# Moving half of a node pass beside another stage: g1 in the first pass of a two-layer graph kernel, x1, norm, h and output beside the second layer at the edges

## The chip, the cores and the metric

The kernel runs on one core of one Trainium2 chip. The metric is the time of one execution on the device in microseconds. A difference is told as a ratio of the two times with its interval.

## What is computed

There are 100000 nodes with 64 features and 50000 edges (src, dst), sorted by dst. Cut to what matters:

```
h  = relu(layernorm(x))                       # first node pass
g  = relu(gcn(h, W1) + b1);  x1 = x + gcn(g, W2) + b2
     gcn(h, W)[d] = sum over edges s->d of (h W)[s] * dinv[s] * dinv[d]  +  (h W)[d] * dinv[d]^2
h  = relu(layernorm(x1))
att= sum(t_r * tanh(h_r + edge_attr))         # t_r, h_r: h of src and dst times the weight of the edge's relation
a  = softmax of att over the edges of one dst
nb = segment_sum(h[src] * a, dst)
out= x1 + leaky_relu((h + nb) @ res_w1.T) + leaky_relu((h * nb) @ res_w2.T)
```

A node without incoming edges has dinv = 1 and nb = 0, so for it g1 = relu(h W1 + b1) W2, x1 = x + g1 + b2 and out = x1 + leaky_relu(h res_w1.T). The kernel computes these values for every node in blocks, and then the values of nodes that are a destination again at the edges, overwriting the output rows of those nodes at the very end.

## The kernel before

The nodes lie in 49 blocks of 2048 rows, 16 rows to a partition: a tile of 128 x 1024 numbers, 512 KB. The edges lie in 28 groups of 14 columns, 392 edges to a partition; a group is a tile of 128 x 896. Five engines run straight programs that meet at semaphores; there is no planner around the change, the order of each engine's work is written out by hand in loops over blocks and groups. SyncE (SP) issues all plain transfers in one queue in order, and GpSimd (POOL) issues all gathers and scatters, one instruction for 128 rows.

The stages, in order of time:

1. Preparation: keys, degrees and places of the edges. GpSimd meanwhile gathers x of each edge's destination (`own`, 392 gathers, the first half of them each followed by a small pause, `gather_slowly`, L1309). A ring of 5 groups holds them; SP stores each group (`keep_own`), the first twelve before the first node pass, the others at turns that `own_after` (L1115) gives.
2. First node pass (`step_t`: VectorE L563, SP L1119, ScalarE L1412): load a block of x, subtract the mean, divide by the root of the variance, relu, and store the rows with two more words, the node's place and its dinv, into `node_rows`, 66 words a row.
3. Second node pass (`step_q`: VectorE L611, SP L1141, ScalarE L1477; TensorE's loop over half blocks with `q_turn` L1697, `q_hidden`, `q_output`, `q_h_turn`, `q_residual` L1727). It loads the normalised rows and x again, transposes (`q_turn`), multiplies by W1 and W2 to g1, adds x and b2 to x1 (`q_x1` L571), normalises x1 to h, and multiplies h by the residual weight for the node's output (`q_result` L605). It stores g1, h and the output. ScalarE empties the banks (`halves`, L1460): one copy of the transposed half, a relu over two banks, a copy of g1, a copy of transposed h and one of the residual product. `over_nodes` (L363) runs the two passes one behind the other on all engines.
4. First layer at the edges (`step_e`, L667): a scan along the edges of rows of `node_rows` that GpSimd gathers by source, then the two products for 14 edges a partition. The gathered rows lie in a ring of 10 groups (`near`); six of the ten lie where the first pass has its tiles, so gathers begin when all rows of the first pass are stored, and the first ten groups are gathered slowly.
5. Second layer at the edges (`step_d`, L797): the same scan over rows of g1 that GpSimd gathers from a table of nodes and edges, x1, its norm, and h at the edges; a few instructions of a sort by relation (`place`) stand at the end of each group.
6. Attention: h of the sources is gathered, the edges are scattered into slots sorted by relation, scores are made by relation and picked back.
7. Softmax, the last products, and the scatter of the results of the destinations.

Each engine takes its instructions strictly in order, so an instruction that waits holds all that stand behind it on its engine.

## Time and profile before

| what | value |
|---|---|
| median of 3 runs | 4788.72 us (4780.78 to 4802.85) |
| the profiled execution | 4803.21 us, its span 4801.5 us |
| granted TensorE clock, mean | 0.656 |
| busy: TensorE / VectorE / ScalarE / GpSimd | 1928.8 (40%) / 2695.9 (56%) / 1356.4 (28%) / 2656.9 us (55%) |
| chain that ended last, by engine | POOL 26%, DVE 21%, issue 17%, unknown 13%, PE 12%, DMA 6%, ACT 4% |
| transfers of one node block | x 512 KB, normalised rows stored 528 KB, read again 512 KB, g1, h and output 512 KB each |

No engine is busy for much more than half of the span, and the chain changes its engine from stage to stage. So the shares of the whole span say little; the profile has to be read stage by stage. In the rows below "idle before" in square brackets is the time that the engine stood still ahead of an instruction, with what released it; "issue" there means that nothing in the profile explains the wait.

### The profile page before, as it was taken

What the parts mean: (1) busy time and instruction counts of PE and PEld (TensorE: products, weight loads), DVE (VectorE), ACT (ScalarE), POOL (GpSimd) and SP (SyncE); (2) the same over time, 40 slices, a digit from 0 to 9 for tenths busy, and PEclk for the clock granted to TensorE, in tenths of its full rate; (3) what the DMA queues carried; (4) which work ended last, traced back from release to release, by engine and by line L of the source; (5) the groups of instructions that cost most, each with busy time, mean ns of one, the idle gap of its engine ahead of it and who ended that gap; (6) DMA issues with size and microseconds to landing.
All of it is one profiled execution on the core that took longest, in us unless ns stands there. A gap on an engine that the chain in (4) does not pass through costs nothing.

```text
span 4801.5 us, 38670 instructions
## 1 busy us (share of the span) xinstructions
PE 1928.8 (40%) x10654; PEld 1535.4 (32%) x10654; DVE 2695.9 (56%) x5055; ACT 1356.4 (28%) x2808; POOL 2656.9 (55%) x2705
## 2 busy tenths in 40 slices
PE   6500028888856530000000013440444267776663
PEld 2200016676634320000000013430333256665563
DVE  9966807778889846666623213541444246444432
ACT  0011205556533321111100111100210121387773
POOL 8877670500058867777677654337334410087786
PEclk9955558889867765555555556665666679566665
DMA  6565626767534333333222223212421232022110
GB/s 227 217 240 163 221 61 213 214 205 223 186 117 128 109 93 111 115 115 115 83 63 74 61 85 105 63 37 78 118 61 46 93 105 63 28 62 61 58 58 26
DMA packets 353879, 540.59 MB, mean 113 GB/s; under 512 B 207936, under 2 KB 220074, under 8 KB 353670
## 3 DMA queue, kind: packets, MB, share of 16 engines
q1 hardware_dynamic: 271910, 438.60, 28.1%
q0 software_dynamic: 81760, 99.52, 8.1%
q8 instruction: 93, 1.52, 0.1%
q14 instruction: 116, 0.95, 0.1%
HBM read 271.64 MB, written 270.30 MB: 113 GB/s over the span
## 4 chain that ended last, share of the span: by engine, by line
POOL 26%; DVE 21%; issue 17%; another core or an unknown queue 13%; PE 12%; DMA 6%; ACT 4%; SPq 1%; POOLq 0%; DVEq 0%; ACTq 0%
POOL arena L1304 14%; POOL work L1304 6%; POOL result L1299 5%; DMA work<-slot_rows 3%; DMA arena<-in_x 3%; PE banks L1843 2%; PE banks L1824 2%; PE banks L1852 2%; DVE t_stat L544 1%; DVE arena L546 1%; DVE arena L560 1%; PE banks L1716 1%; DVE t_stat L551 1%; PE banks L1903 1%
## 5 line engine op out<-in xcount | busy, mean ns | idle before, releaser
L1299 POOL DMA_INDIRECT slot_rows<-work,dsafe x392 | 394.3, 1006 | 601.1 <-ACT work L1566 439.8
L1299 POOL DMA_INDIRECT result<-work,outi x392 | 474.2, 1210 | 437.9 <-DVE work L1007 316.1
L1304 POOL DMA_INDIRECT arena<-input_and_place_by_node,src_i x252 | 297.9, 1182 | 474.3 <-DVE arena L678 393.2
L1304 POOL DMA_INDIRECT work<-in_x,dsafe x392 | 436.2, 1113 | 131.1 <-issue 83.8
L1304 POOL DMA_INDIRECT arena<-g_by_node_and_edge,m_idx x392 | 435.8, 1112 | 121.2 <-issue 119.2
L1304 POOL DMA_INDIRECT arena<-h_by_node_and_edge,m_idx x392 | 387.9, 990 | 119.5 <-issue 119.5
L603 DVE SCALAR_TENSOR_TENSOR work<-work 128x1024 f32<-128x1024 f32 (+1 forms) x77 | 116.6, 1515 | 325.2 <-issue 137.5
L1810 PE MATMUL banks<-ident,work 128*128 128x128 f32 x520 | 108.8, 347 | 451.0 <-DMA work<-slot_rows 299.1
L1304 POOL DMA_INDIRECT work<-input_and_place_by_node,src_i x140 | 173.4, 1238 | 191.0 <-issue 181.9
L1702 PE MATMUL banks<-ident,arena 128*128 128x128 f32 x392 | 70.4, 309 | 501.9 <-issue 425.8
L1843 PE MATMUL banks<-pos,ident 112*128 112x128 f32 (+1 forms) x784 | 177.9, 363 | 214.8 <-DVE spare L898 122.2
L1716 PEld LDWEIGHTS banks<-w_sb,work 128*128 128x128 f32 x1568 | 210.1, 214 | 99.3 <-issue 99.3
L1824 PE MATMUL banks<-work 128*128 x1040 | 197.4, 351 | 103.3 <-ACT work L1571 69.4
L1785 PE MATMUL banks<-last_run,carry 128*128 128x64 f32 x4 | 1.1, 362 | 577.9 <-DVE last_run L825 577.9
L1566 ACT COPY work<-work 128x896 f32<-128x896 f32 x28 | 47.7, 1702 | 652.3 <-DVE work L865 513.2
L1716 PE MATMUL banks<-w_sb,work 128*128 128x64 f32 x1568 | 224.9, 302 | 11.2 <-issue 11.2
L1810 PEld LDWEIGHTS banks<-ident,work 128*128 128x128 f32 x520 | 75.2, 176 | 472.4 <-DMA work<-slot_rows 260.8
L1914 PE MATMUL banks<-work,ident 128*128 128x65 f32 x784 | 169.1, 410 | 128.0 <-ACT work L1648 85.1
L1843 PEld LDWEIGHTS banks<-pos,ident 112*128 112x128 f32 (+1 forms) x784 | 136.5, 245 | 252.6 <-DVE spare L898 154.4
L1824 PEld LDWEIGHTS banks<-work 128*128 128x128 f32 x1040 | 175.4, 255 | 125.0 <-issue 123.8
L1702 PEld LDWEIGHTS banks<-ident,arena 128*128 128x128 f32 x392 | 51.7, 159 | 511.7 <-issue 446.3
L873 DVE TENSOR_TENSOR dsti<-banks,work 128x256 f32<-128x256 f32 x65 | 27.5, 424 | 320.2 <-remote 205.2
(329 smaller groups left out, 6470.4 us busy)
## 6 DMA issues: line engine op xcount, KB each, us to landing
slot_rows<-work SPq DMA_DIRECT2D x60, 832.0 KB
work<-slot_rows SPq DMA_DIRECT2D x130, 384.0 KB
arena<-in_x SPq DMA_DIRECT2D x96, 512.0 KB
input_and_place_by_node<-arena SPq DMA_DIRECT2D x49, 528.0 KB
arena<-input_and_place_by_node SPq DMA_DIRECT2D x49, 512.0 KB
g_by_node_and_edge<-arena SPq DMA_DIRECT2D x49, 512.0 KB
h_by_node_and_edge<-arena SPq DMA_DIRECT2D x49, 512.0 KB
arena<-x_of_destination SPq DMA_DIRECT2D x56, 448.0 KB, 3.2
```

The source lines that it names most:

```text
L544: ot.do(v.tensor_reduce(st[:, 0, :], cols(xin), AX.X, ALU.add))
L546: tt(cols(xin), cols(xin), wide(st[:, 1, :], CB), ALU.subtract).then_inc(T["centered"], 1)
L603: return stt(out=to, in0=of, scalar=0.01, in1=of, op0=ALU.mult, op1=ALU.max)
L1299: pool.indirect_dma_start(out=table[:, :], out_offset=bass.IndirectOffsetOnAxis(ap=idx, axis=0), in_=of, in_offset=None, bounds_check=boun ...
L1304: pool.indirect_dma_start(out=to, out_offset=None, in_=table[:, :], in_offset=bass.IndirectOffsetOnAxis(ap=idx, axis=0)).then_inc(signal, 16)
L1702: ins = transpose(bank(0)[:, k * P:(k + 1) * P], qh0[:, b % 3, half + k * P:half + (k + 1) * P], ident[:])
L1716: ins = matmul(bank(4 + n % 2)[:, k * D:(k + 1) * D], qhid[:, n % 2, at:at + P], w2_sb[:], start=True, stop=True)
L1810: ins = transpose(bank(j % 2)[:, k * P:(k + 1) * P], slot_w[:, j % SB, k, D:RW], ident[:])
L1824: ins = matmul(bank(2 + j % 3)[:, at], slot_ht[:, q, at], flat[:, w], start=True, stop=True)
L1843: ins = matmul(bank(6)[:, c * P:(c + 1) * P], ident[0:n, at:at + 1].to_broadcast([n, P]), lanes_t[0:n, :], start=True, stop=True)
L1852: ins = matmul(bank(5 + i % 2 * 2)[:, c * KH:c * KH + n], lane_hot[:, i % 2, c * P:(c + 1) * P], slot_score[k % 2][:, 0:n], start=True, st ...
L1914: ins = matmul(bank(7)[:, 0:DW], ident[:], fmask[:, k, :], start=g == 0 and k == 0, stop=False, skip_group_check=True)
```

## The change

The first node pass makes g1 as well. ScalarE copies the normalised rows out of the 66-word rows into a flat tile (`t_flat`) instead of SP loading them again; TensorE and ScalarE then run the W1 and W2 products three blocks behind, and SP stores g1 of block b-4 in step b. Of the old second pass x1, the norm, h and the output remain, with g1 and x loaded again. They are cut into 52 steps, which two functions hand out to the groups of the two edge layers:

```
+Q_STEPS = NB + 3
+Q_EARLY = 0
+        def beside_e(g):
+            return range(g * Q_EARLY // GE, (g + 1) * Q_EARLY // GE)
+        def beside_d(g):
+            late = Q_STEPS - Q_EARLY
+            return range(Q_EARLY + g * late // GE, Q_EARLY + (g + 1) * late // GE)
```

With Q_EARLY = 0 all steps stand beside the second layer, two in 24 groups and one in 4. VectorE takes them after `step_d`, ScalarE between the square and the root of its group, SP after the group's stores, and TensorE in a loop of their own.

```
             for g in range(GE):
                 step_d(g)
+                for k in beside_d(g):
+                    step_q(k)
...
+            def q_x1(b):
+                x1 = qx[:, b % QX]
                 dve.wait_ge(q_in[b % 3], 32 * (b // 3 + 1) + (16 if b == NB - 1 else 0))
+                link(tt(x1, qg1_in[:, b % 2], x1, ALU.add), Q["added"], b + 1)
+                tt(cols(x1), cols(x1), b2_over(CB), ALU.add).then_inc(Q["x1"], 1)
...
             def step_q(k):
+                if k < NB:
+                    q_x1(k)
+                if 1 <= k <= NB:
+                    q_variance(k - 1)
+                    q_h_rows(k - 1)
+                if k >= 3:
                     q_result(k - 3)
                 if k < NB:
                     q_centre(k)
...
+            def t_flat(b):
+                act.wait_ge(T["h"], 2 * (b + 1))
+                after(act, Q["turned"], 2 * (b - 2))
+                copy(cols(qh0[:, b % 3]), trows[:, b % 2, :, 0:D]).then_inc(T["flat"], 1)
...
+            for b in range(NB + 4):
+                step_t(b)
+                if b == 3:
+                    q_turned(0)
+                if b >= 3:
+                    halves(b - 3)
 
             def step_q(k):
+                if 0 <= k - 2 < NB:
+                    for n in (2 * k - 4, 2 * k - 3):
+                        q_h_turned(n)
+                    for n in (2 * k - 4, 2 * k - 3):
+                        q_o_rows(n)
+                if 1 <= k <= NB:
+                    q_root(k - 1)
...
                 activation(dsq, dxc, ACT.Square).then_inc(S["square"], 1)
+                for k in beside_d(g):
+                    step_q(k)
+                    if k < NB:
+                        q_square(k)
                 act.wait_ge(S["var"], GE + g + 1)
```

In SP's first pass the turns of `own_after` become 7 + 5 (g - 12) // 2 instead of 10 + 7 (g - 12) // 2. GpSimd begins the gathers of neighbours when all rows of the first pass are stored and copied flat. The first edge layer uses one bank for both its transposes and one pair of banks for both its hidden products, since the residual products now use banks 4 and 5 and h's transposes bank 1. The memset of the relation weights and their two loads move from ahead of the second layer to behind it, because the node steps' tiles lie in that space, and the waits for all node stores move with them.

## Rows read from the trace of the kernel before

**Rows 1.** Windows: length; busy PE, PEld, DVE, ACT, POOL; clock, DMA share, GB/s.

```profile
231.00:597.00 366.00, 0.00 (x0) 0.00 (x0) 260.86 (x398) 62.34 (x98) 275.60 (x318) 0.50 0.64 207
597.00:725.00 128.00, 33.84 (x112) 22.46 (x112) 8.29 (x11) 10.68 (x14) 94.74 (x174) 0.50 0.28 63
725.00:1339.00 614.00, 524.23 (x3416) 415.04 (x3416) 497.77 (x626) 356.35 (x574) 71.50 (x112) 0.89 0.67 208
1339.00:1608.00 269.00, 157.22 (x817) 110.83 (x817) 255.76 (x345) 99.02 (x158) 207.10 (x156) 0.73 0.39 122
1804.00:2373.00 569.00, 0.69 (x2) 0.50 (x2) 395.48 (x552) 96.01 (x112) 425.62 (x382) 0.50 0.37 112
```

**Rows 2.** Timeline of VectorE, L678, first and last of four.

```profile
1694.15 1.69 DVE L678 TENSOR_TENSOR arena<-arena 128x896 f32<-128x896 f32 x1 [8.43 <-DMA arena<-input_and_place_by_node,src_i]
...
1757.78 1.67 DVE L678 TENSOR_TENSOR arena<-work 128x896 f32<-128x896 f32 x1 [8.49 <-DMA work<-input_and_place_by_node,src_i]
```

**Rows 3.** Timeline of SP's transfers, first node pass: start, duration.

```profile
279.76 0.43 SPq L1080 DMA_DIRECT2D arena<-in_x  x1
...
436.75 0.32 SPq L1080 DMA_DIRECT2D input_and_place_by_node<-arena  x1
...
446.55 0.32 SPq L1080 DMA_DIRECT2D input_and_place_by_node<-arena  x1
...
565.15 0.32 SPq L1080 DMA_DIRECT2D input_and_place_by_node<-arena  x1
...
570.58 0.32 SPq L1080 DMA_DIRECT2D input_and_place_by_node<-arena  x1
```

**Rows 4.** Timeline of TensorE near 635.

```profile
635.65 0.27 PE L1716 MATMUL banks<-w_sb,work 128*128 128x64 f32 x1 [1.16 <-issue]
637.06 0.47 PE L1716 MATMUL banks<-w_sb,work 128*128 128x64 f32 x1 [1.14 <-issue]
```

**Rows 5.** Lines of GpSimd, 500 to 597: count, busy, mean, idle before.

```profile
L1304 POOL DMA_INDIRECT work<-in_x,dsafe x66 | 69.7, 1056 | 33.5 <-issue 19.6 <-DMA x_of_destination<-work 13.9
```

**Rows 6.** Lines of ScalarE.

```profile
L1431 ACT ACTIVATE work<-banks,b_sb 128x1024 f32<-128x1024 f32 x98 | 110.1, 1123 | 45.0 <-remote 22.4 <-PE banks L1709 20.5 <-issue 1.7
...
L1438 ACT COPY arena<-banks 128x512 f32<-128x512 f32 x98 | 56.7, 579 | 110.3 <-PE banks L1716 47.1 <-remote 40.2 <-issue 23.0
...
L1564 ACT COPY work<-arena 128x896 f32<-128x896 f32 x28 | 26.1, 932 | 199.2 <-DMA slot_rows<-work,dsafe 157.8 <-DMA arena<-h_by_node_and_edge,m_idx 41.5
```

**Rows 7.** Timeline of TensorE in the second node pass.

```profile
1025.03 1.06 PE L1724 MATMUL banks<-ident,arena 128*128 128x128 f32 x4
1025.89 1.92 PE L1732 MATMUL banks<-res_sb,work 128*128 128x128 f32 x8
1027.59 0.77 PE L1702 MATMUL banks<-ident,arena 128*128 128x128 f32 x4
...
1031.18 0.61 PE L1724 MATMUL banks<-ident,arena 128*128 128x128 f32 x4
1031.63 1.06 PE L1732 MATMUL banks<-res_sb,work 128*128 128x128 f32 x8
1032.52 0.60 PE L1702 MATMUL banks<-ident,arena 128*128 128x128 f32 x4
```

**Rows 8.** Timeline of VectorE at both ends of the second layer.

```profile
1779.56 3.47 DVE L720 MEMSET work<- 128x4096 f32 x1 [0.84 <-issue]
...
1803.56 2.16 DVE L803 TENSOR_TENSOR_SCAN arena<-arena 128x960 f32<-128x960 f32 x1 [19.27 <-ACT arena L1537]
...
2371.51 1.67 DVE L859 TENSOR_TENSOR work<-work,ends 128x896 f32<-128x896 f32 x1 [7.82 <-DMA h_last<-h_by_node_and_edge,last_i]
...
2373.27 2.16 DVE L865 TENSOR_TENSOR_SCAN work<-work 128x960 f32<-128x960 f32 x1
```

**Rows 9.** Lines of VectorE in the second node pass.

```profile
L609 DVE TENSOR_TENSOR work<-arena,work 128x1024 f32<-128x1024 f32 x49 | 60.0, 1225 | 1.7
...
L590 DVE TENSOR_REDUCE q_stat<-arena 128x16 f32<-128x1024 f32 x49 | 59.3, 1211 | 0.4 <-ACT arena L1458 0.4
```

More of the change, by code:

```diff
@@ L326, in build @@
         consts, prep, prep_pe, prep_act = sem("pool_steps"), sem("prep_steps"), sem("prep_products"), sem("prep_roots")
-        T = sems("t", "steps centered square var std h")
+        T = sems("t", "steps centered square var std h flat")
         t_in, t_out = ring("t_x_loaded", 3), ring("t_rows_stored")
@@ L556, in t_rows @@
                 after(dve, t_out[b % 2], 16 * (b // 2))
+                after(dve, T["flat"], b - 1)
                 v.tensor_copy(trows[:, b % 2, :, D:TW], mv[:, b * CB:(b + 1) * CB, :]).then_inc(T["h"], 1)
@@ L719, in _ @@
             od = oe
-            od.did(v.memset(rel_sb, 0.0))
             od.did(v.memset(erun[:, 1], 0.0))
             od.wait()
-            at_step["zero"] = od.n
             def sort_starts(k):
@@ L847, in _ @@
             all_landed(dve, d_h, EDGE_ROWS)
-            dve.wait_ge(zeroed, 16 * ZN)
+            nodes_done(dve)
             oc = oe
+            oc.do(v.memset(rel_sb, 0.0))
+            at_step["zero"] = oc.n
             oc.did(v.memset(by_feature(pmat)[:, :, GT:SC], 0.0))
@@ L1190, in _ @@
                     keep_g1(g - 1)
+                for k in beside_e(g):
+                    step_q(k)
             keep_g1(GE - 1)
@@ L1436, in q_g1_rows @@
                 after(act, q_g1[b % 2], 16 * (b // 2))
-                after(act, Q["added"], n - 3)
                 copy(qg1[:, b % 2, at], bank(4 + n % 2)).then_inc(Q["g1"], 1)
@@ L1448, in q_o_rows @@
                 after(act, Q["out"], b - 1)
-                copy(qlk[:, b % 2, at], bank(6 + n % 2)).then_inc(Q["os"], 1)
+                copy(qlk[:, b % 2, at], bank(4 + n % 2)).then_inc(Q["os"], 1)
             def q_root(b):
@@ L1498, in e_turned @@
                 after(act, S["h"], 2 * g + c - 1)
-                copy(eat[:, c * MM:c * MM + w], bank(c)[:, 0:w]).then_inc(S["at"], 1)
+                copy(eat[:, c * MM:c * MM + w], bank(0)[:, 0:w]).then_inc(S["at"], 1)
             def e_hidden(g, c):
@@ L1519, in _ @@
                     e_square(g + 1)
+                for k in beside_e(g):
+                    step_q(k)
                 e_turned(g, 0)
@@ L1523, in _ @@
                 e_hidden(g, 1)
+                for k in beside_e(g):
+                    if k < NB:
+                        q_square(k)
             act.wait_ge(fix["pe"], 2)
-            copy(fix_t[0:D, :], bank(1)[0:D, 0:P]).then_inc(fix["act"], 1)
+            copy(fix_t[0:D, :], bank(0)[0:D, P:2 * P]).then_inc(fix["act"], 1)
             act.wait_ge(fix["pe"], 3)
@@ L1698, in q_turn @@
                 b, half = n // 2, n % 2 * MM
-                pe.wait_ge(q_in[b % 3], 32 * (b // 3 + 1) + (16 if b == NB - 1 else 0))
+                pe.wait_ge(T["flat"], b + 1)
                 after(pe, Q["at"], n)
@@ L1731, in q_residual @@
                     at = slice(k * P, (k + 1) * P)
-                    ins = matmul(bank(6 + n % 2)[:, at], qht[:, n % 2, at], res1_sb[:], start=True, stop=True)
+                    ins = matmul(bank(4 + n % 2)[:, at], qht[:, n % 2, at], res1_sb[:], start=True, stop=True)
                 ins.then_inc(Q["o"], 1)
             q_turn(0)
-            for n in range(QN + 6):
+            for n in range(QN + 1):
                 if n + 1 < QN:
@@ L1758, in e_hidden @@
                 pe.wait_ge(S["at"], 2 * g + c + 1)
-                after(pe, S["relu"], 2 * g + c - 1)
+                after(pe, S["relu"], 2 * g + c)
                 at = slice(c * MM, c * MM + w)
-                matmul(bank(2 + 2 * c)[:, 0:w], w1_sb[0:D, :], eat[0:D, at], start=True, stop=True)
-                matmul(bank(3 + 2 * c)[:, 0:w], w1_sb[D:P, :], eat[D:P, at], start=True, stop=True).then_inc(S["h"], 1)
+                matmul(bank(2)[:, 0:w], w1_sb[0:D, :], eat[0:D, at], start=True, stop=True)
+                matmul(bank(3)[:, 0:w], w1_sb[D:P, :], eat[D:P, at], start=True, stop=True).then_inc(S["h"], 1)
             def e_output(g, c):
@@ L1773, in _ @@
             for g in range(GE):
+                for k in beside_e(g):
+                    step_q(k)
                 pe.wait_ge(S["a"], g + 1)
@@ L1789, in _ @@
             pe.wait_ge(fix["ve"], at_step["fix a"])
-            transpose(bank(1)[0:D, 0:P], fix_two[:, 0:D], ident[:]).then_inc(fix["pe"], 1)
+            transpose(bank(0)[0:D, P:2 * P], fix_two[:, 0:D], ident[:]).then_inc(fix["pe"], 1)
             pe.wait_ge(fix["act"], 1)
@@ L1802, in _ @@
             relation_totals(0)
+            for k in range(Q_EARLY, Q_STEPS):
+                step_q(k)
+            pe.wait_ge(Q["os"], QN)
             carried(0, D, 1)
```

150 lines of the change are left out of this document (65 added, 85 removed).

## The prediction

> **What bounds the kernel now.** I read the windows by stage first, then the queue of transfers in the first node pass, then single instructions of each stage. In the windows [rows 1] the reader sees five stages with five limits. In 231 to 597 (first node pass, 49 blocks) no matmul runs, and VectorE is busy 261 of 366 us. 597 to 1339 is the second node pass, with TensorE at 524 of 614 us in its body and a granted clock of 0.89. The first layer at the edges fills VectorE until 1608 (256 of 269 us). The second layer at the edges, 1804 to 2373, has VectorE busy only 395 of 569 us while GpSimd issues 382 of its 392 gathers there; TensorE does nothing (0.7 us) and has clock 0.50, its lower level. The change empties the 742 us of the second node pass into the first pass and into those idle 174 us of VectorE.
>
> Two things lie under this. First, of the 392 neighbour gathers 84 were issued in 597 to 725 and 56 in the next window (112 instructions, each second a pause) [rows 1], so 140 lay ready when the first layer began. Once that lead is used up, VectorE idles 8.4 us a group for the next rows [rows 2]: three groups take 63.6 us, so 14 gathers need 21.2 us, against some 13 us of VectorE work. Second, there are stretches in which every engine crawls while GpSimd issues gathers back to back. In the first pass the stores of two blocks are 5.43 us apart at 565, but 9.80 at 437 [rows 3]; at 635 matmuls of one sequence that wait for nothing ("issue") start 1.4 us apart [rows 4]; and in 597 to 725 VectorE works for 8 us only and TensorE does 112 products [rows 1], of some 72 a block (3528 in 49 blocks). The stretch in the first pass lasts until about 500, where GpSimd has to wait 13.9 us for a stored group [rows 5].
>
> **The first pass, with g1 in it.** Per block ScalarE now has root and square (62.3 us / 49 = 1.27 [rows 1]), the flat copy, and from the second pass two relus (1.12) and four copies of 128x512 (0.58) [rows 6]. The flat copy is not in the trace: L1564 moves 896 elements in 64-wide pieces in 0.93 us [rows 6], which for 1024 makes 1.07. The far ends are 0.58 (half its width) and 2 us (twice L1564); I take 1.07. Sum: 1.27 + 1.07 + 2.25 + 2.32 = 6.9 us. TensorE: a half block of the second pass takes 4.93 us from transpose to transpose at full level (2.4 GHz), of which 1.34 belong to the h part that leaves [rows 7]; so 3.6, or 7.2 a block. Neither hides the other wholly: while ScalarE does g1 copy, root, flat, square and the next copy (0.58 + 2.34 + 0.58 = 3.5 us), TensorE has one half in hand; its next transpose waits for that copy and its next first product for the relu behind it (another 1.1). Walking through gives 7.8 us a round. At the lower level (1.2 GHz) products take 1.75 times as long (1.06 against 0.61, 1.92 against 1.06 [rows 7]) and a round is about 13. The second pass had 0.89 with loads that TensorE waited for; the new one waits for none, so I take 8.6. VectorE (5.43 us a block [rows 3]) and the DMA (512, 528 and 512 KB a block, 180 GB/s, against 208 [rows 1]) hide under it.
>
> The queue is free for block 2 at 280 [rows 3]. 51 rounds of 8.6 are 439; the first three run without products at 5.4 (-9): 710. A stretch comes on top. GpSimd may be five groups ahead of what is stored, and groups are now stored every 2.5 rounds (21 us, before 3.5 of 5.43 = 19), so it meets its wait about as early. I take 55 us, in which one round passes instead of six: 45 us, bounds 0 and 120 (some 134 us, as from 366 to 500, at 80 a block, the 1.6 blocks of 597 to 725). Last g1 at 755, where the second pass ended at 1339: -584.
>
> **The first layer at the edges.** Now its gathers can start only when all node rows are stored, about two rounds before the last g1: 736. All 392 lie in front of it. 28 x 21.2 = 594; the 140 slow ones have a pause each, 0 to 12 us more; I take 600 (from below 530, at 1.35 a gather as in 500 to 597 [rows 5], without VectorE in the way). Last rows at 1336, and from there to the first scan of the second layer 45.8 us as before (1757.78 to 1803.56 [rows 2, 8]): 1382. From g1 to this scan it is 627 us, before 464: +163. The edges' bank changes (one bank for both transposes, two for the hidden product) add perhaps 2 us to a chain that has 8 us of gather wait over it: 0; without this cover 28 x 2.
>
> **The second layer, with the node steps.** VectorE has its 395.5 us [rows 1] and what the second pass gave it, 8.3 + 497.8 = 506.1 [rows 1], less 0.3 us a block because x1 is added in two 1024-wide instructions (1.23 each [rows 9]) in place of four: 491. It does nothing like that in 569 us, so VectorE becomes the bound and the gathers (392 x 1.4) hide. Gaps between linked instructions: 3%, as in the filled part of the first layer, 27. Tail wait for h_last 7.8 [rows 8]. Together 921.
>
> Then the waits of the order written out. 52 steps on 28 groups: 24 groups have two, 4 have one. After centring block k VectorE has x1 of the next (2 x 1.23) and the reduction of its squares (1.21 [rows 9]), with a small instruction 3.9 us, until it needs the root of k. ScalarE gets to that root only behind square (1.27 with the root), a copy of 0.58, TensorE's second transpose 1.06, two residual products of 1.92 and a copy of 0.58: 7.4 us at the lower level. So 3.5 us late in each second step of a group. In the first step VectorE has a place round ahead of x1: between 0 and 3.5 late, I take 1.7. 24 x 3.5 + 28 x 1.7 = 132, less the steps at both ends: 120. At full level (0.61, 1.06) 33. TensorE's granted clock is 0.50 in this stage [rows 1], so I price by the lower level. Sum 1041; first scan of the next stage at 2423, before 2373.3 [rows 8]: +50.
>
> Small ones: rel_sb's memset (3.47 us) goes behind the second layer, under the 7.8 us wait for h_last [rows 8]; uncovered it costs its 3.5. Its two loads go on SP behind the first h load and ahead of the second, which VectorE needs while gathers still run; uncovered at most their 1 MB at 208 GB/s, 5 us. The last result waits once more for the residual, 5 us. I leave both at 0.
>
> **Sum.** -584 + 163 + (1041 - 570) = +50. The profiled execution took 4803.2 (span 4801.5), so 4853 by it; it lies 14.5 above the median of 4788.7, for which I say 4840. Runs shown spread by 22 us; 0.5% (24 us) is about what can be told from no change.
>
> **Weighed against the skill.** Matmuls that wait for nothing stood 1.4 us apart beside gathers [rows 4]. The Trainium skill, "Runtime: NRT & Kernel Launch", section "Instruction fetch mechanics", says that each sequencer fetches its next page of instructions on its own while it executes, and that this is mostly hidden. By that rule the new pass would have no such stretch and the sum would be 45 us less, which is the first rival below; the rows of this kernel are against it.
>
> **Rivals.**
> No stretch: stored groups hold GpSimd back so early that nothing crawls. For it: from 500 to 597 blocks pass at 5.43 beside gathers. Against it: two stretches in 450 us. -45: 4795, no change. 15%.
> Faster, by TensorE's answer in the second layer: if it comes at full level, or ScalarE gets to the root before VectorE needs it, 120 falls to 33. -87: 4753. It decides from the point where waits are under some 70 us in all. For it: 0.73 in the first layer [rows 1], where products also come group by group. Against it: 0.50 in this stage. 18%.
> Far slower, the first pass starved: its TensorE stream is as dense as that of 597 to 725. The stretch is 120 in place of 45: +75, 4915; with a second one of half that length 4955. Against it: GpSimd has to wait once its five groups are full. 12%.
> Forecast 45% (own range 4800 to 4900); 10% for something else, such as the first layer not bound by gathers (530 in place of 600: 4770). That the change fails to do what it says I leave out: no step stands beside the first layer, as Q_EARLY is 0, and all 52 are handed out beside the second.
>
> Slower is 0.38 of the forecast's 0.45, all of the starved case, a few of each other: 0.58. Same 0.18. Faster, mostly the full-level case, part of the no-stretch one and of the rest: 0.24. Range 4715 (no stretch and full level together come to 4708) to 4945.
>
> **What will show it.** Last g1 stored near 755 with rounds of 8 to 9 us; VectorE idle 8 us a group through the whole first layer, 28 times, on neighbour rows; the second layer some 1040 us long, VectorE over 85% busy, its waits on ScalarE's root (L1454's successor), and none of ScalarE on gathers; later stages as before. I'm wrong if the first layer takes under 560 us, if the second takes under 960, or if the first pass ends after 850.

## The result and the profile after

The changed kernel takes 5025.1 us (median of 9 runs, 5006.5 to 5050.3), the kernel before 4792.4 (10 runs): a ratio of 1.0484, interval 1.0461 to 1.0508. Medians here are over all executions of a kernel, while ratios leave out its profiled execution and those over 1.5% above its fastest, so a ratio can differ from that of the medians. The forecast was slower, at 4840, with a range up to 4945. The sign held; the loss is some 230 us by 50. The profiled execution of the changed kernel took 5021.2 us, and the sum of the prediction, taken against the profiled execution of before, was 4853: 168 us are to be found.

The windows of the changed kernel, cut where its stages end (last g1 made, first scan of the second layer, first scan of the next stage); columns as in [rows 1]:

```profile
231.00:858.00 627.00, 434.90 (x2352) 310.29 (x2352) 272.62 (x396) 306.51 (x440) 302.52 (x372) 0.72 0.49 167
858.00:1481.00 623.00, 334.64 (x1215) 235.01 (x1215) 365.32 (x495) 148.75 (x230) 476.73 (x503) 0.50 0.30 90
1481.00:2603.00 1122.00, 256.64 (x1178) 228.62 (x1178) 887.34 (x1094) 266.52 (x406) 405.95 (x385) 0.55 0.46 147
2603.00:5019.00 2416.00, 986.68 (x5115) 875.73 (x5115) 940.24 (x2491) 681.60 (x1778) 1252.91 (x1172) 0.63 0.23 67
```

| stage | forecast | measured | missed by |
|---|---|---|---|
| last g1 made at | 755 | 858 | +103 |
| from there to the first scan of the second layer | 627 | 623 | -4 |
| second layer | 1041 | 1122 | +81 |
| all behind it | 2428 as before | 2416 | -12 |

So two stages hold the whole miss. The first pass, seen in shorter windows:

```profile
300.00:310.00 10.00, 9.61 (x67) 6.96 (x67) 5.54 (x8) 5.29 (x8) 8.04 (x15) 0.99 0.40 130
310.00:380.00 70.00, 16.02 (x57) 11.08 (x58) 5.90 (x9) 9.71 (x15) 47.42 (x54) 0.53 0.18 53
380.00:430.00 50.00, 48.68 (x198) 33.70 (x195) 22.75 (x34) 25.90 (x38) 15.10 (x15) 0.57 0.46 156
430.00:460.00 30.00, 28.09 (x196) 20.41 (x195) 21.66 (x31) 23.01 (x34) 20.08 (x18) 1.00 0.76 248
460.00:500.00 40.00, 18.40 (x72) 12.56 (x71) 10.69 (x15) 11.62 (x17) 23.07 (x23) 0.55 0.32 100
690.00:835.00 145.00, 136.58 (x946) 99.51 (x945) 90.83 (x133) 115.05 (x168) 24.92 (x30) 1.00 0.62 214
```

The pass has a good start (67 products in 10 us), then a stretch of 70 us with 57 products; then 50 us in which TensorE is busy without a break (48.7 of 50) and yet does only 198 products, as the granted clock is 0.57; then full level (2.4 GHz), then the next stretch. (A stretch, here and below, is a time in which TensorE does few products and the engines behind it stand still with it.) Only from 690 on, when GpSimd has no more than 30 instructions in 145 us, does the pass run undisturbed: 946 products. The stores of g1 are 7.3 us apart there, and 12.9 us apart at the lower level (1.2 GHz). How one stretch looks from inside, by the timeline of TensorE and ScalarE:

```profile
342.94 0.26 PE L1746 MATMUL banks<-w_sb,work 128*128 128x64 f32 x1 [1.14 <-issue]
343.66 0.47 PE L1746 MATMUL banks<-w_sb,work 128*128 128x64 f32 x1 [0.45 <-issue]
345.77 0.26 PE L1746 MATMUL banks<-w_sb,work 128*128 128x64 f32 x1 [1.64 <-issue]
362.58 0.58 ACT L1458 COPY arena<-banks 128x512 f32<-128x512 f32 x1 [26.28 <-remote]
```

The products are those of [rows 4] again, with nothing to wait for and over a microsecond apart; ScalarE's copy of the finished bank comes after 26 us of standing still. When ScalarE or VectorE is released, it does its next few instructions at the usual pace. GpSimd's own timeline beside such a stretch, one gather every 1.25 us:

```profile
471.40 0.94 POOL L1316 DMA_INDIRECT work<-in_x,dsafe  x1 [0.30 <-issue]
472.65 0.94 POOL L1316 DMA_INDIRECT work<-in_x,dsafe  x1 [0.30 <-issue]
473.90 0.94 POOL L1316 DMA_INDIRECT work<-in_x,dsafe  x1 [0.30 <-issue]
```

VectorE in the two layers, by lines (busy, mean ns, idle before with what ended it), first layer above, second below. The first two are the wait for neighbour rows that [rows 2] shows, 196 us in 27 groups; the third is the wait for ScalarE's root:

```profile
L685 DVE TENSOR_TENSOR arena<-arena 128x896 f32<-128x896 f32 x17 | 28.8, 1692 | 110.5 <-DMA arena<-input_and_place_by_node,src_i 110.5
L685 DVE TENSOR_TENSOR arena<-work 128x896 f32<-128x896 f32 x10 | 16.9, 1693 | 85.8 <-DMA work<-input_and_place_by_node,src_i 85.8
...
L607 DVE RECIPROCAL q_stat<-q_stat 128x16 f32<-128x16 f32 x49 | 12.4, 253 | 198.2 <-ACT q_stat L1474 154.8 <-issue 43.4
```

And four of the 49 waits of that last line, by the timeline:

```profile
1566.09 0.25 DVE L607 RECIPROCAL q_stat<-q_stat 128x16 f32<-128x16 f32 x1 [33.76 <-issue]
...
1618.69 0.25 DVE L607 RECIPROCAL q_stat<-q_stat 128x16 f32<-128x16 f32 x1 [30.74 <-ACT q_stat L1474]
...
1632.17 0.25 DVE L607 RECIPROCAL q_stat<-q_stat 128x16 f32<-128x16 f32 x1 [3.25 <-ACT q_stat L1474]
...
1697.24 0.25 DVE L607 RECIPROCAL q_stat<-q_stat 128x16 f32<-128x16 f32 x1 [2.89 <-ACT q_stat L1474]
```

The first two are 64.5 us together and belong to a stretch at the head of the second layer, where GpSimd issues 89 instructions in 119 us. The other 47 are 133.7 us, 2.8 us each.

### The profile page after: what moved, and what is told of

The parts are those of the page before. It is cut to its first block, busy times and chain, and to the rows that moved or that the text cites. A ratio compares the mean times of both kernels' runs of the same rounds, so it can differ in the third digit from the quotient of the medians.

```text
span 5019.5 us, 38620 instructions
## 1 busy us (share of the span) xinstructions
PE 2159.2 (43%) x10654; PEld 1703.1 (34%) x10654; DVE 2691.3 (54%) x4957; ACT 1406.1 (28%) x2857; POOL 2628.7 (52%) x2705
## 3 DMA queue, kind: packets, MB, share of 16 engines
q1 hardware_dynamic: 177830, 438.60, 26.1%
## 4 chain that ended last, share of the span: by engine, by line
POOL 22%; issue 20%; DVE 19%; PE 16%; another core or an unknown queue 12%; ACT 6%; DMA 3%; POOLq 0%; SPq 0%; DVEq 0%; ACTq 0%
POOL work L1316 7%; POOL arena L1316 7%; POOL result L1311 6%; PE banks L1746 3%; DMA work<-slot_rows 3%; PE banks L1882 2%; PE banks L1762 2%; PE banks L1891 2%; PE banks L1863 2%; PE banks L1738 2%; DVE tmp_b L758 1%; DVE arena L614 1%; DVE work L620 1%; DVE q_stat L594 1%
## 5 line engine op out<-in xcount | busy, mean ns | idle before, releaser
L1316 POOL DMA_INDIRECT arena<-g_by_node_and_edge,m_idx x392 | 412.7, 1053 | 523.0 <-ACT arena L1563 407.3
L1316 POOL DMA_INDIRECT work<-in_x,dsafe x392 | 431.9, 1102 | 249.5 <-DMA x_of_destination<-work 135.3
L1754 PE MATMUL banks<-ident,work 128*128 128x128 f32 x392 | 99.7, 404 | 863.7 <-issue 359.5
L1754 PEld LDWEIGHTS banks<-ident,work 128*128 128x128 f32 x392 | 64.6, 202 | 891.1 <-issue 602.5
L1849 PE MATMUL banks<-ident,work 128*128 128x128 f32 x520 | 110.9, 353 | 443.2 <-DMA work<-slot_rows 264.5
L1746 PEld LDWEIGHTS banks<-w_sb,work 128*128 128x128 f32 x1568 | 227.3, 230 | 106.7 <-issue 104.3
L1746 PE MATMUL banks<-w_sb,work 128*128 128x64 f32 x1568 | 242.1, 318 | 10.5 <-issue 8.3
L1849 PEld LDWEIGHTS banks<-ident,work 128*128 128x128 f32 x520 | 76.3, 179 | 464.8 <-DMA work<-slot_rows 285.5
L1953 PEld LDWEIGHTS banks<-work,ident 128*128 128x128 f32 x784 | 165.8, 325 | 127.3 <-ACT work L1678 64.4
L918 DVE SCALAR_TENSOR_TENSOR spare<-pos,src_i,banks 128x144 f16<-128x144 f16 (+1 forms) x392 | 139.3, 355 | 112.0 <-remote 51.9
L614 DVE SCALAR_TENSOR_TENSOR work<-work 128x1792 f32<-128x1792 f32 x28 | 56.8, 2027 | 255.8 <-ACT work L1655 137.7
```

Of the source, the lines that this page charges most:

```text
L614: return stt(out=to, in0=of, scalar=0.01, in1=of, op0=ALU.mult, op1=ALU.max)
L918: stt(out=picked[:, 0:n], in0=tile_no[:, 0:n], scalar=tile_of[:, t:t + 1], in1=bank(5 + i % 2 * 2)[:, c * KH:c * KH + n], op0=ALU.is_equal ...
L1316: pool.indirect_dma_start(out=to, out_offset=None, in_=table[:, :], in_offset=bass.IndirectOffsetOnAxis(ap=idx, axis=0)).then_inc(signal, 16)
L1746: ins = matmul(bank(4 + n % 2)[:, k * D:(k + 1) * D], qhid[:, n % 2, at:at + P], w2_sb[:], start=True, stop=True)
L1754: ins = transpose(bank(1)[:, k * P:(k + 1) * P], qh[:, b % 2, half + k * P:half + (k + 1) * P], ident[:])
L1849: ins = transpose(bank(j % 2)[:, k * P:(k + 1) * P], slot_w[:, j % SB, k, D:RW], ident[:])
```

## The experiments

The first question was whether the stretches come from the gathers or from TensorE's own stream; the second what the order of ScalarE's work costs; the third whether a better place for the node steps exists. Each chip ran the kernel before as well, and ratios are taken against that. In the stage columns of the table at the end of this section stand the profiled executions, one for each kernel.

**Gathers with one pause.**

```
-  (gather_slowly if g < GE // 2 else gather)(own[...
+  gather_slowly(own[...
```

> The changed kernel with the small pause behind every gather of the destinations' x, not only behind the first half (1.39 us a gather as from 232 to 300, before 1.25). Theory gathers: the stretches of the first pass (310 to 380, 460 to 500, 560 to 570, 668 to 680) and the lower clock after each come from gathers issued back to back; without them every round takes the 7.3 us of 720 to 818, the last g1 is made near 680 instead of 835, and the time is 4870 us (4840 to 4900). Rival TensorE: the lower level belongs to the pass's own stream of products; rounds stay a mix of 7.3 and 12.9 us, only the stall time goes, last g1 near 780, time 4970. Rival pacing: the gathers, now later, end behind the pass and hold up the neighbour rows; time 5025 or more.

Measured: 4973.5 us, ratio 1.0448 (1.0419 to 1.0478), by 1.0484. The last g1 came at 815, and stretches stood at 340 to 400, 460 to 480 and 600 to 630. None of the three answers written down came true, and the pause was too small to test the theory: in its timeline two gathers are 1.34 us apart where nothing else runs, by 1.25, and not the 1.39 that I had counted on from windows in which VectorE held gathers up.

**ScalarE's root first.**

```
             def step_q(k):
+                if 1 <= k <= NB:
+                    q_root(k - 1)
                 if 0 <= k - 2 < NB:
                     ...
-                if 1 <= k <= NB:
-                    q_root(k - 1)
```

> The changed kernel with ScalarE's root of a node block moved ahead of the four copies of the block before in each node step beside the second layer. Theory order: VectorE's 198 us of waits ahead of its reciprocal (L607) come from those copies and TensorE's products between them; they fall under 25 us, the second layer goes from 1122 to about 940 us, and the time is 4840 us (4820 to 4870). Rival lateness moves on: the square of the next block, which now stands alone behind the copies, and the result's wait for the residual copies take their place; the second layer stays over 1040 us and the time over 4940.

Measured: 4836.0 us, ratio 1.0104 (1.0065 to 1.0143). The second layer took 979 us by 1122. VectorE's longest waits there:

```profile
DVE estat L799 <- ACT estat L1581: 29.3, 3, 26.1
DVE arena L810 <- issue: 25.3, 2, 23.7
DVE q_stat L607 <- ACT q_stat L1474: 13.2, 47, 0.3
```

The columns are the sum, the number of waits and the longest. The 47 ordinary waits are 0.3 us each. The 23.7 us of the second line end at the first scan, so they lie ahead of the stage. What is left in it is one wait of 26.1 us at another instruction, the stretch again, which the new order doesn't touch: with smaller stops beside it, that is why the stage is 979 us and not the 940 expected. The rival, lateness moving on to the square or the result, falls.

**20 of 52 steps beside the first layer.**

```
-Q_EARLY = 0
+Q_EARLY = 20
```

> The changed kernel with 20 of its 52 node steps handed out beside the first layer (Q_EARLY = 20). Theory idle: that layer waits for gathers some 7 us a group, 196 us in all, and takes 20 steps of 8.5 us for nothing; the second layer loses 20 x 10.6 = 212 us; time 4815 us (4790 to 4850). Rival contention: a fuller VectorE stretches the gathers (1.72 us each where it was full in the kernel before, 1.51 where it waited), 392 x 0.21 = 82 us on the first layer; time 4895. Rival waits: ScalarE's root stands behind copies there too and the chain through the banks adds 4 us a step; no gain beyond 100 us, time 4930 or more.

Measured: 4687.9 us, ratio 0.9868 (0.9818 to 0.9918), 1.3% below the kernel before. By stages of its profile: first layer 650 by 623, second 853 by 1122, and the first pass, whose code is the same, ends at 743 by 858. So 115 of the 337 us that this run has over the changed kernel are not the edit's doing. The edit itself cost 27 us in the first layer, where theory idle had no cost and rival contention 82 us, and gave back 269 us in the second, by 212 expected. The pass has one stretch, from 403 to 463, and behind it a granted clock of 0.93 and then 0.98. Its windows inside that stretch and outside:

```profile
420.00:440.00 20.00, 0.79 (x3) 0.58 (x2) 0.00 (x0) 0.00 (x0) 15.12 (x17) 0.50 0.14 26
540.00:560.00 20.00, 18.61 (x128) 13.17 (x126) 14.76 (x22) 15.65 (x24) 16.03 (x14) 1.00 0.82 266
```

Inside, VectorE stands still and GpSimd starts 17 instructions in 20 us; outside, VectorE is busy and it is 14, 1.43 us each, because some gathers take longer beside VectorE:

```profile
544.52 0.94 POOL L1316 DMA_INDIRECT work<-in_x,dsafe  x1 [0.30 <-issue]
545.77 1.60 POOL L1316 DMA_INDIRECT work<-in_x,dsafe  x1 [0.31 <-issue]
...
550.20 1.77 POOL L1316 DMA_INDIRECT work<-in_x,dsafe  x1 [0.31 <-issue]
```

So the pass seems to have two ways to run. At full speed VectorE's work would hold the gathers to a pace that does no harm; once it stands still, they come faster and would keep it standing. This loop is argued from the two windows, and no run shows it by itself. As the same code runs either way, a single profile of this pass is a draw.

**Four pauses from the thirteenth group on.**

```
-                pool.memset(pause[:], 0.0).then_inc(consts, 1)
-                pool.wait_ge(consts, next(rests))
+                for _ in range(times):
+                    pool.memset(pause[:], 0.0).then_inc(consts, 1)
+                    pool.wait_ge(consts, next(rests))
...
+                    gather_slowly(own[...], ..., 1 if g < 12 else 4)
```

> The changed kernel with four small pauses behind each gather of the destinations' x from the thirteenth group on, where one pause had moved a gather only from 1.25 to 1.29 us beside an idle VectorE. Theory backlog: in a stretch gathers are issued every 1.25 us, faster than some 1.41 us that the queue takes for one, so it lasts until GpSimd is held by a group not yet stored; at 1.5 us or more no backlog can form, all rounds take 7.3 us, the last g1 is made near 715, and the time is 100 us below the changed kernel's, 4920 where the kernel before takes 4790 (ratio 1.027). Rival TensorE: the stretches and the lower clock come from the pass's own products and instructions; the pass still ends between 780 and 840 (ratio 1.045). Rival pacing: the gathers end after the pass, which costs the neighbour rows as much as the pass gains (ratio 1.045, with the pass at 715).

Measured: 4932.3 us, ratio 1.0347 (1.0310 to 1.0384). Gathers are 1.81 us apart:

```profile
408.39 0.95 POOL L1316 DMA_INDIRECT work<-in_x,dsafe  x1 [0.27 <-POOL pause L1325]
409.34 0.59 POOL L1325 MEMSET pause<- 128x2 f32 x4
410.20 1.08 POOL L1316 DMA_INDIRECT work<-in_x,dsafe  x1 [0.27 <-POOL pause L1325]
```

In 300 to 775 TensorE's waits that nothing in the profile explains add up to 0.3 us, by 35 in the changed kernel in 300 to 835: no stretch. But SP now waits for the late groups, and the blocks' loads and the stores of g1 behind them: TensorE stands still for 57.9 us in seven waits for ScalarE, and the pass ends at 788. The products of this window took 406 us at a granted clock of 0.80, by 336 in the run without late gathers below, so the lower level cost more here than the waits, without any stretch. The time lies between the 1.027 of theory backlog and the 1.045 of rival pacing: theory backlog is right that slower gathers take the stretches away and wrong that all rounds then run at 7.3 us, and rival pacing has part of the time. An end at 788 is also what rival TensorE said, but its stretches are gone.

**The same gathers, TensorE's code moved.**

```
+            for _ in range(37):
+                transpose(bank(7)[:, 0:P], ident[:], ident[:])
```

> The changed kernel with 37 idle transposes at the head of TensorE's first pass, while it waits for the first block: nothing but the place of its later instructions moves. Theory placement: the stretches begin where TensorE's instructions have to come in at a bad moment, so the pass ends elsewhere, by 30 us or more, and stably so (ratio 1.02 or 1.06). Theory backlog alone: where the gathers stand as before, the pass ends within 25 us of 815 and the ratio stays 1.043 to 1.053.

Measured: 4952.6 us, ratio 1.0395 (1.0340 to 1.0451), its runs between 4897 and 4973; the profiled execution took 4897 and has its last g1 at 746:

```profile
300.00:375.00 75.00, 14.43 (x69) 10.33 (x68) 5.65 (x8) 6.56 (x10) 54.48 (x68) 0.57 0.17 39
375.00:730.00 355.00, 329.07 (x2246) 237.76 (x2247) 245.66 (x351) 286.11 (x418) 192.98 (x168) 0.99 0.72 236
```

One stretch at the start, then none in 355 us with the same gathers. Neither theory is borne out as written: the pass ended elsewhere, as placement wants, but not stably so. The run says that it takes little to tip the pass from one way to the other.

**No late gathers at all.**

```
-            for g in range(GE):
+            for g in range(OWN_EARLY):
                 after(pool, own_kept[g % OWN], 16 * (g // OWN))
...
+                if g < OWN_EARLY:
+                    sp.wait_ge(own_got[g % OWN], 16 * GT * (g // OWN + 1))
```

> The changed kernel without the gathers of the last 16 of 28 groups of the destinations' x (left out; their groups are stored as they lie, so the edges' values are wrong). Theory backlog: with no gather beside TensorE there is no stretch and no fall of the clock; rounds of 7.3 us from 300 on, the last g1 at 665 to 690, the neighbour rows start that much earlier: 145 us less than the changed kernel, ratio 1.015 to 1.025, and its spread below 30 us. Rival TensorE: stretches come from the pass's own instructions; the pass ends past 740.

The last 16 groups are not gathered, so the values at the edges are wrong, and the run only prices those gathers. Measured: 4832.5 us, ratio 1.0071 (1.0046 to 1.0096); that is 193 us less than the changed kernel, where 145 were expected. The pass in one window:

```profile
300.00:655.00 355.00, 335.96 (x2320) 243.76 (x2320) 245.82 (x359) 291.21 (x425) 10.05 (x18) 1.00 0.64 225
```

The clock is 1.00 throughout, TensorE busy 336 of 355 us, the stores of g1 7.3 us apart from the first to the last. The last g1 is at 680, and 25 of the last 40 us are a stretch beside the first neighbour gathers. This is the price of gathers beside the pass: 858 - 680 = 178 us in the changed kernel. Between 300 and 838 TensorE stood still there for 111 us (538 - 427 busy) by 19, and its products took 427 us by 336, at a granted clock of 0.75 by 1.00. Rival TensorE falls: the stretches don't come without gathers.

**Two pauses, and a group stored every 3 rounds.**

```
-                return [g for g in range(OWN_EARLY, GE) if 7 + 5 * (g - OWN_EARLY) // 2 == turn]
+                return [g for g in range(OWN_EARLY, GE) if 7 + 3 * (g - OWN_EARLY) == turn]
...
+                    gather_slowly(own[...], ..., 1 if g < 12 else 2)
```

> The changed kernel with two pauses behind each gather of the destinations' x from the thirteenth group on (1.46 us by 1.29 for one and 1.81 for four), and a group stored every 3 rounds instead of every 2.5, so that SP never waits for it. Theory backlog: no stretch and no wait for a group: the last g1 at 670 to 720 in every run, 100 to 140 us less, ratio 1.02 to 1.03. Rival pacing as with four pauses: rounds of 9 us held by the gathers, pass to 760, ratio 1.035. Rival threshold: 1.46 is still too fast, stretches stay, ratio over 1.04.

Measured: 4894.4 us, ratio 1.0216 (1.0164 to 1.0267), last g1 at 755. Gathers are 1.5 us apart, no stop of TensorE is longer than 2.3 us, and yet:

```profile
300.00:728.00 428.00, 395.66 (x2312) 282.85 (x2310) 247.12 (x361) 295.79 (x426) 269.64 (x645) 0.85 0.61 203
```

Stops cost 32 us, but the products take 396 us by the 336 of the run without late gathers: some rounds still ran at the lower level. Pacing gives back 103 of the 178 us. The ratio is the one of theory backlog, the pass is not: its 755 lies behind the 670 to 720 expected.

**A shorter lead.**

```
-                after(pool, own_kept[g % OWN], 16 * (g // OWN))
+                if g >= 2:
+                    pool.wait_ge(own_kept[(g - 2) % OWN], 16 * ((g - 2) // OWN + 1))
```

> The changed kernel with GpSimd at most two groups of the destinations' x ahead of what is stored, by 5. Theory lead: a stretch feeds itself (VectorE stands still, so gathers go every 1.25 us) and ends only when GpSimd has to wait for a stored group; with two groups of lead (at most 28 gathers, 35 us) none is longer than 35 us by 70 before, fewer rounds run at the lower clock behind them, and the last g1 is made near 750; ratio 1.025 to 1.04. Rival frequency: stretches come as often as GpSimd is let go, shorter but more, and the pass ends at 800 or later; ratio 1.045 or more.

Measured: 5000.5 us, ratio 1.0438 (1.0403 to 1.0473), last g1 at 838. Theory lead holds for the length (the longest stop of TensorE is 6.8 us by 28.5) and fails for the time: stretches come back as often as GpSimd is let go, and the clock in 300 to 812 is 0.73, by 0.74 in the changed kernel. Rival frequency stands.

**The kernel before, with its two stretches paced.** One pause behind all gathers of x of the destinations:

> The kernel before with the small pause behind every gather of the destinations' x. Theory gathers: the stretch from 366 to 500 in its first pass goes (14 blocks of 9.8 us become 5.4, 60 us), while the one at 597 to 725, beside the gathers of neighbours, stays; these begin as early as before or up to 50 us sooner; time 4735 us (4720 to 4780). Rival TensorE or pacing: nothing to gain, as no product runs in that pass; time 4780 to 4800.

Measured: 4765.8 us by 4764.6, ratio 1.0010 (0.9983 to 1.0037). The first pass ended at 545 instead of 597 with VectorE busy 19.5 of every 20 us, so even one pause was enough where no product runs; but the second pass then crawled from 545 to 720. The gain went into the next stretch.

Four pauses behind the first 140 neighbour gathers instead:

> The kernel before with four pauses instead of one behind each of the first 140 gathers of neighbours, which stand beside its second node pass. Theory backlog: the stretch from 597 to 725, in which 1.6 blocks pass, goes; the second node pass runs at 12 us a block from the start and ends near 1205 instead of 1339; the 140 rows are there by 870, so the first layer is no longer: 130 us less, ratio 0.965 to 0.98. Rival TensorE: the second pass has its slow start whatever the gathers do; ratio 0.995 to 1.005. Rival pacing: slower gathers reach into the first layer and take the gain back; the pass ends early and the ratio is 0.99 or more.

Measured: 4690.9 us, ratio 0.9792 (0.9770 to 0.9815). The window that in [rows 1] has 112 products:

```profile
597.00:725.00 128.00, 108.17 (x741) 81.94 (x742) 96.81 (x123) 76.82 (x120) 100.38 (x301) 0.94 0.79 228
```

That is 741 products, at a granted clock of 0.94. Both together:

> The kernel before with one pause behind all gathers of the destinations' x and four behind the first 140 of the neighbours. The first alone ended the first node pass 52 us earlier (545 by 597) and gained nothing, as the stretch beside the second pass ended at 720 all the same; with that one gone as well, theory backlog keeps both gains: 100 us of the second and some 50 of the first, ratio 0.965 to 0.972. Rival: something behind them sets the end, 0.977 or more.

Measured: 4694.3 us, ratio 0.9798 (0.9765 to 0.9830), no more than the second alone: a slow start of the second pass, 83 products in 545 to 610, took the first pass's gain.

**Versions put together.** ScalarE's root first and 28 steps beside the first layer, without and with the four pauses:

> The changed kernel with ScalarE's root first and 28 of 52 node steps beside the first layer, one a group. Theory: VectorE has some 13 + 8.6 us a group there beside gathers of 21.2, so that layer takes 660 to 690 us instead of 609, and the second, with 24 steps and no late root, 610 to 650 instead of 1122; with a first pass of either length the time is 4500 to 4640 us. Rival contention: gathers of 1.7 us each beside a full VectorE make 24 us a group, 720 us, and the second layer keeps 700: 4650 or more.

> The same with the four pauses as well. Theory backlog: the first pass ends near 715 in every run, the time is 4490 to 4530 us and its spread is below 40 us. Rival TensorE: no difference to the kernel without the pauses beyond 20 us. Rival pacing: slower than it.

Measured: 4714.0 us, ratio 0.9832 (0.9789 to 0.9875), and 4674.9 us, ratio 0.9718 (0.9647 to 0.9789). In the first the layers took 748 and 711 us, near the rival's 720 and 700: with 28 steps the first layer is no longer free. The pauses gain 39 us by the medians and some 55 by the ratios, whose intervals just touch, which speaks for the gathers. Theory backlog's 4490 to 4530 within 40 us was missed all the same: the runs were 4613 to 4693, and the last g1 of the profiled one came at 806, not near 715.

ScalarE's root first, 22 steps, two pauses, a group every 3 rounds:

> The same gathers, ScalarE's root first, and 22 of 52 node steps beside the first layer. Expected from the parts: first scan of the first layer at 710 to 760, the first layer 640 to 660, the second 740 to 760 (395 + 491 x 30 / 52 + 60 + 26 us), 2412 behind them: 4510 to 4590, ratio 0.945 to 0.962. Rival: a stretch moves into the first layer or the second, where TensorE now works beside gathers as well; 4620 to 4700.

Measured: 4777.2 us, ratio 0.9966 (0.9943 to 0.9988): what the rival said would happen, though slower than its 4620 to 4700. The first pass was mended (last g1 at 737), and a stretch of 175 us stood in the first layer, from 1040 to 1215, beside neighbour gathers without a pause. VectorE inside it, by the timeline:

```profile
1098.97 2.16 DVE L688 TENSOR_TENSOR_SCAN arena<-arena 128x960 f32<-128x960 f32 x1
1194.26 0.24 DVE L662 RECIPROCAL estat<-estat 128x14 f32<-128x14 f32 x1 [93.13 <-issue]
```

93 us for a root that ScalarE could not give, as it was waiting for one bank after another from TensorE, whose own stops in 1060 to 1240 that wait for nothing are 52, 36 and 17 us long.

20 steps, the same pauses, and GpSimd at most 3 and 2 groups ahead in the two layers:

```
-                after(pool, S["d1"], 2 * (g - NBR + 1))
-                after(pool, S["place"], g - NBR + 1)
+                after(pool, S["d1"], 2 * (g - 3 + 1))
+                after(pool, S["place"], g - 3 + 1)
...
-                after(pool, G["d1"], g - SUM2 + 1)
+                after(pool, G["d1"], g - 2 + 1)
```

> ScalarE's root first, 20 node steps beside the first layer, two pauses behind the late gathers of the destinations' x and a group stored every 3 rounds, and GpSimd at most 3 groups ahead of the first layer's scans (by 10) and 2 of the second's (by 4). Theory lead: with 22 steps and the longer lead a stretch of 175 us stood in the first layer (140 gathers of lead x 1.25) and one of 120 in the second; these go or shrink to under 55 and 35 us: first scan of the first layer at 760, first layer 640 to 690, second 740 to 790, 2412 behind them: 4560 to 4640, ratio 0.953 to 0.97. Rival frequency: short stretches in many groups; ratio 0.985 or more.

Measured: 4618.7 us, ratio 0.9639 (0.9605 to 0.9672), below both kernels and below the kernel before with its pauses. Its two layers:

```profile
745.00:1435.00 690.00, 381.57 (x1651) 296.09 (x1651) 556.16 (x704) 208.55 (x341) 477.86 (x505) 0.57 0.46 140
1435.00:2176.00 741.00, 148.93 (x742) 141.38 (x742) 696.87 (x884) 203.18 (x296) 417.32 (x385) 0.57 0.55 169
```

VectorE is busy 697 of 741 us in the second and 556 of 690 in the first, and all waits for ScalarE's root in the second are 11.8 us.

| kernel | last g1 at | to second layer | second layer | behind it | ratio |
|---|---|---|---|---|---|
| the change | 858 | 623 | 1122 | 2417 | 1.048 |
| one pause | 815 | 628 | 1110 | 2407 | 1.045 |
| shorter lead | 838 | 609 | 1115 | 2427 | 1.044 |
| code moved | 746 | 624 | 1111 | 2414 | 1.040 |
| four pauses | 788 | 624 | 1102 | 2405 | 1.035 |
| two pauses | 755 | 609 | 1119 | 2424 | 1.022 |
| no late gathers | 680 | 609 | 1121 | 2431 | 1.007 |
| root first | 826 | 624 | 979 | 2408 | 1.010 |
| 20 steps early | 743 | 650 | 853 | 2412 | 0.987 |
| root first, 28 early | 847 | 748 | 711 | 2398 | 0.983 |
| root first, 28 early, four pauses | 806 | 765 | 707 | 2411 | 0.972 |
| root first, 22 early, two pauses | 737 | 841 | 772 | 2414 | 0.997 |
| root first, 20 early, two pauses, short leads | 745 | 690 | 741 | 2419 | 0.964 |

## Why the prediction was right in sign and wrong in size

**What bounds the kernel before** was read right, with one word too many: in a stretch not every engine crawls. TensorE's products do; ScalarE and VectorE wait for its banks in turn and work at their usual pace once released. Where no product runs, as from 366 to 500 in [rows 3], ScalarE stands still for most of the 134 us ahead of its root and its square, 62 us of that with nothing in the profile that it waits for.

**The first pass.** The round was right at both levels: 7.3 us at full level by 7.8 worked out, 12.9 at the lower by 13. The step that failed is the stretch: "I take 55 us, in which one round passes instead of six: 45 us, bounds 0 and 120". 51 rounds of 7.33 from 280, less the 9 us of the first three, end at 645; the last g1 came at 858, so stretches and what they left behind took 213 us, for which the sum had 45, and 65 in rounds of 8.6. Two things were overlooked. The stretch was taken as one event that a full ring ends; the windows show five (from 310, 460, 560, 668 and 836 on), and [rows 1] had a second one in 597 to 725 that said so, in the very place where products stand beside gathers. And a stop was priced at its own length alone, while TensorE came out of each at the lower level: half of the loss is products, not stops. A pass about as long as forecast exists: the one with 20 steps early has a single stretch of 60 us and its last g1 at 743.

**The first layer** came to 4 us of the forecast: 623 by 627, and VectorE waits 7.3 us a group for neighbour rows in 27 groups, by 8.4 read in [rows 2]. From the first gather to the use of the last rows it took 604 us, by 600 forecast. That the whole came so close is in part luck, as the gathers began 33 us ahead of the last g1 and not 19, since a stretch held g1 up, and the way from the last rows to the first scan took 51 us by 45.8.

**The second layer.** VectorE's work was forecast at 395.5 + 491 = 886.5 us and is 887.3. The order of ScalarE's work was priced at 3.5 us late in each second step of a group (3.25 measured) and 1.7 in each first (2.8 to 2.9): the 47 ordinary waits are 133.7 us by 120. The rest of the miss, 64.5 us in two waits, is a stretch at the head of the stage, which the sum did not have there; with root first the ordinary waits went and a stretch of 26 us stayed; without late gathers in the first pass the line kept its 197.5 us. By the size of the terms: of 168 us missed, 103 lie in the first pass, 64.5 in the stretch of the second layer, 14 in ScalarE's root, and -12 and -4 come off elsewhere. The prediction's own mark for being wrong, a first pass that ends after 850, was met.

**The rivals.** No stretch: against it stands every run of the changed kernel that leaves these gathers as close together as it has them; the run without late gathers is what it would have been, and the second layer still makes that one no faster than before. TensorE's answer at full level: the clock in the second layer is 0.55 and the waits stayed. The starved first pass was the nearest, and its price, one more stretch or two in that pass (4915 to 4955), fell short for the same reason as the forecast's: no lower level behind a stretch, none outside the pass.

The rule weighed in the prediction, from the Trainium skill, "Runtime: NRT & Kernel Launch", section "Instruction fetch mechanics", is that an engine's sequencer fetches its next page of instructions while it executes the current one, and that this is mostly hidden. The trace agrees as far as it goes: no packet that brings instructions took over 3.1 us in any of the runs. What failed is the use that the prediction made of the rule, that without a slow fetch there would be no stretch: the runs show stretches of 60 to 175 us. In the longest one, in the run with root first and 22 steps early, this is the profile's list of packets for 1140 to 1180, where TensorE's stop of 52 us ends (at 1162) and the one of 17 us begins:

```profile
DMA packets 1026, 1.09 MB, mean 27 GB/s; under 512 B 512, under 2 KB 512, under 8 KB 1026
q0 software_dynamic: 1026, 1.09, 17.8%
```

All of them belong to gathers, and none brings instructions. So that stop did not end with the arrival of a page of instructions, and none was under way; whether a fetch had been asked for and not begun, the trace does not show.

**What stays open.** Which part of the chip holds TensorE while gathers come every 1.25 us, and what tips a pass from one way into the other. "Backlog", the name of the theory in the expectations, is not shown: the software queue moved 1084 and 1026 packets in two windows of 40 us inside the longest stretch, 32 to a gather, so a gather every 1.18 and 1.25 us. That is the rate at which gathers were issued, and not the 1.41 us that the expectation took for the queue.

## What to carry to other kernels

Where a profile shows stops that nothing explains beside back-to-back gathers, count the places in which the change puts products beside gathers, and price a stop in each, with the products behind it at the lower clock level; don't carry one stop over from a stage without products. Pace the gathers, bound how far GpSimd may run ahead, and look at the next stage that has gathers, since one mended stretch here turned up again there. When a step is moved into another engine's order, put what the critical engine waits for (the root) ahead of what nobody waits for soon (the copies): that one edit shortened the second layer by 143 us, some 120 of them in the waits for the root.

## What was not expected of the hardware

- A gather beside an idle VectorE is issued every 1.25 us and every 1.34 with one small pause, and beside TensorE's products in the first pass both gave stretches; 1.43 (held up by VectorE), 1.5 and 1.81 us gave none there, though the granted clock still fell at the last two. In the first pass of the kernel before, where no product runs, 1.34 was slow enough.
- A gather's instruction takes 0.94 us alone and up to 1.77 beside VectorE in the pass with 20 steps early. The Trainium skill, "GPSIMD Engine Reference", section "1. Specifications", says that GpSimd shares its SBUF interfaces with VectorE, with contention where a VectorE instruction runs in a 2-port performance mode or has two SBUF inputs. The trace agrees for two inputs: in 480 to 620 of that run the 19 gathers that mostly ran beside the subtraction of the mean (L554, two inputs) took 1.77 us on average, and the 19 beside a reduction of one tile (L552) 0.95. That this is what keeps the pass running is argued above, not shown.
- The granted clock of the pass was 0.85 with two pauses, where TensorE had no stop over 2.3 us, by 1.00 without late gathers; the same products took 60 us more. With four pauses, where TensorE waited for data up to 13.4 us at a time, it was 0.80, and they took 70 us more.
